# Attention of two layers: the input normalised and turned one step ahead, products interleaved with the transposes, one bias wait per layer

## The edit

The normalisation runs two tiles ahead in its statistics and one step ahead in its application; the input is turned and copied during the step before its scores. The scores of a step now come first on PE. Per chunk c the turned values, key products and turned probabilities follow one another, with the adding up one chunk behind; the value products come last. ScalarE and the ring of banks follow the new order. Layer 1's score chunks are 4, 6, 6 heads and no longer 6, 6, 4, so that the turned input has room in bank 0. Each layer's scaled bias (`ybias_n`) is made in its own stage, and ScalarE waits for that one alone.

```diff
         def ring_place(a, kind, c):
-            return "krvp".index(kind) * a.chunks + c
+            return 3 * a.chunks + c if kind == "v" else 3 * c + "rkp".index(kind)
...
+            def turn_input(n, u):
+                pe.wait_ge(s.xn, n + 1)
+                at_least(pe, s.shift, (n - 1) * C + 1)
+                pe.transpose(bank[0][:, 384:512], xn[:, u, :], ident[:, :]).then_inc(s.xt_ps, 1)
...
             def step(n, j):                                                   # PE
-                if within(n, 0, NB):
-                    pe.wait_ge(s.xn, n + 1)
-                    ...transpose of xn, then the key products of all chunks
...
+                    for c, (h, k) in enumerate(a.score_chunks):               # scores first
+                        at_least(pe, s.shift, (n - 1) * C + c + 1)
+                        pe.matmul(bank[c][:, 0:k * S2], xnT[:, u, 0:P], keys(a, q)[:, u, h:h + k, :]...)
+                for c in range(C):
+                    ...turn values c; key products c; turn probabilities c
+                    if c == 1 and within(n, 0, NB - 1):
+                        turn_input(n + 1, 1 - u)
+                    if c > 0 and within(n, 1, NB + 1):
+                        add_up(n, c - 1)
+                for c in range(C):
+                    ...value products c
+                    if c == 0 and within(n, 1, NB + 1):
+                        add_up(n, C - 1)
...
-            act.wait_ge(const.ybias, 2)
+            act.wait_ge(const.ybias, a.layer + 1)
...
             def step(n, j):                                                   # ScalarE
+                for c in range(C):
+                    ...copy turned values c; exp(n, u, c); copy keys c; copy turned probabilities c
+                    if c == 1 and within(n, 0, NB - 1):
+                        copy_input(n + 1, 1 - u)
+                ...copy values of all chunks
...
+            dve.wait_ge(a.load, 16 * 5)                                       # VectorE
+            dve.tensor_scalar(ybias_n[:, a.layer:a.layer + 1], ybias[:, a.layer:a.layer + 1],
+                              1.0 / a.product_chunks[0][1], None, ALU.mult).then_inc(const.ybias, 1)
             arrive(0, 0)
             ln_stats(dve, s, 0, 0, 1)
-            ln_apply(dve, s, 0, 0, 1, s.xt_ps)
-            if a.layer == 0:
-                for b in attn:
-                    dve.wait_ge(b.load, 16 * 5)
-                    dve.tensor_scalar(ybias_n[:, b.layer:b.layer + 1], ybias[:, b.layer:b.layer + 1], ...)
+            arrive(1, 1)
+            ln_stats(dve, s, 1, 1, 1)
+            ln_apply_one(dve, s, 0, 0)
...
             def step(n, u):                                                   # VectorE
+                ln_apply_one(dve, s, n + 1, 1 - u)
                 ...maxima and differences of the score chunks
-                ln_apply(dve, s, n + 1, 1 - u, 1, s.xt_ps)
+                arrive(n + 2, u); ln_stats(dve, s, n + 2, u, 1)               # was n + 1, ahead of the maxima
                 ...sums, reciprocal, probabilities, adding to x
...
-                Attention(1, 2, 16, ((0, 6), (6, 6), (12, 4)), ((0, 3), (3, 3), (6, 2)), ((0, 4), (4, 4), (8, 2)))]
+                Attention(1, 2, 16, ((0, 4), (4, 6), (10, 6)), ((0, 3), (3, 3), (6, 2)), ((0, 4), (4, 4), (8, 2)))]
```

More of the change, by code:

```diff
@@ L315, in ln_rstd, with ln_apply_one @@
             pool.tensor_tensor(rstd[:, u, 0:g], ve[:, u, 0:g], mhalf[:, 0:g], ALU.pow).then_inc(s.rstd, 1)
+        def ln_apply_one(dve, s, n, u):
+            dve.wait_ge(s.rstd, n + 1)
+            at_least(dve, s.xt_ps, n - 1)
+            dve.tensor_scalar(xn[:, u, :], tile(n), mv[:, u, 0, 0:1], rstd[:, u, 0:1], ALU.subtract, ALU.mult)\
+               .then_inc(s.xn, 1)
         def ln_apply(dve, s, n, u, g, transposed):
@@ L334, in __init__ @@
                 self.wide = sum(k for _, k in turn_chunks) * P
-                self.xt_chunk = next(c for c, (_, k) in enumerate(score_chunks) if k == 4)
                 self.load = (loads.attn0, loads.attn1)[layer]
@@ L471, in add_up @@
                     ins.then_inc(s.y_ps, 1)
+            turn_input(0, 0)
             def step(n, j):
@@ L476, in step @@
                 if within(n, 0, NB):
-                    pe.wait_ge(s.xn, n + 1)
[L479 to L485, removed]
+                    pe.wait_ge(s.xt_sb, n + 1)
+                    pe.wait_ge(s.t_sb, (n - u + 2) * C)
+                    for c, (h, k) in enumerate(a.score_chunks):
+                        at_least(pe, s.shift, (n - 1) * C + c + 1)
+                        pe.matmul(bank[c][:, 0:k * S2], xnT[:, u, 0:P],
+                                  keys(a, q)[:, u, h:h + k, :].rearrange("p h j -> p (h j)"),
+                                  start=True, stop=True).then_inc(s.s_ps, 1)
                 if within(n, 1, NB + 1):
                     pe.wait_ge(s.vt_sb, (n + u) * C)
-                    for c, (first, count) in enumerate(a.turn_chunks):
+                for c in range(C):
+                    h, k = a.product_chunks[c]
+                    first, count = a.turn_chunks[c]
+                    if within(n, 1, NB + 1):
                         ring_free(pe, a, n, "r", c)
@@ L495, in step @@
                         ins.then_inc(s.v_ps, 1)
[L496 to L504, removed]
+                    if within(n, 0, NB - 2):
+                        ring_free(pe, a, n, "k", c)
+                        products(pe, foldT, s.t_ps, n + 2 - u, ring(a, "k", c), u * a.heads // 2 + h, k)
+                    if within(n, 1, NB + 1):
+                        if c == 0:
+                            pe.wait_ge(s.probs, n)
                         ring_free(pe, a, n, "p", c)
@@ L509, in step @@
                         ins.then_inc(s.pt_ps, 1)
-                if within(n, 0, NB):
[L512 to L521, removed]
+                    if c == 1 and within(n, 0, NB - 1):
[3 more added lines that the diff above has]
+                for c in range(C):
+                    h, k = a.product_chunks[c]
+                    if within(n, 0, NB - 2):
+                        ring_free(pe, a, n, "v", c)
+                        products(pe, foldV, s.vt_ps, n + 2 - u, ring(a, "v", c), u * a.heads // 2 + h, k)
+                    if c == 0 and within(n, 1, NB + 1):
+                        add_up(n, C - 1)
             steps(pe, step, NB + 1, 4, 5, by=4)
@@ L539, in attn_act, with copy_input @@
                 copy_values(act, a, 0, bank[RING[(2 * j + 1) % 4]], h, k)
+            def copy_input(n, u):
+                act.wait_ge(s.xt_ps, n + 1)
+                at_least(act, s.s_ps, (n - 1) * C)
+                nc.scalar.copy(xnT[:, u, 0:P], bank[0][:, 384:512]).then_inc(s.xt_sb, 1)
             def exp(n, u, c):
@@ L545, in exp @@
                 nc.scalar.activation(e, e, ACT.Exp, scale=HD ** -0.5).then_inc(s.ex, 1)
+            copy_input(0, 0)
             def step(n, j):
                 u, q = j % 2, j // 2
[L549 to L559, removed]
+                for c in range(C):
+                    h, k = a.product_chunks[c]
+                    first, count = a.turn_chunks[c]
+                    if within(n, 1, NB + 1):
+                        if c == 0:
+                            at_least(act, s.y_ps, n - 1)
                         act.wait_ge(s.v_ps, (n - 1) * C + c + 1)
@@ L562, in step @@
                           .then_inc(s.v_sb, 1)
[L563 to L568, removed]
+                    if within(n, 0, NB):
+                        exp(n, u, c)
+                    if within(n, 0, NB - 2):
+                        act.wait_ge(s.t_ps, (n + 2) * C + c + 1)
+                        copy_keys(act, a, 1 - q, ring(a, "k", c), u * a.heads // 2 + h, k)
+                    if within(n, 1, NB + 1):
                         act.wait_ge(s.pt_ps, (n - 1) * C + c + 1)
@@ L571, in step @@
                           .then_inc(s.pt_sb, 1)
-                if within(n, 0, NB):
+                    if c == 1 and within(n, 0, NB - 1):
+                        copy_input(n + 1, 1 - u)
+                if within(n, 0, NB - 2):
                     for c in range(C):
-                        exp(n, u, c)
+                        h, k = a.product_chunks[c]
+                        act.wait_ge(s.vt_ps, (n + 2) * C + c + 1)
+                        copy_values(act, a, 1 - q, ring(a, "v", c), u * a.heads // 2 + h, k)
             steps(act, step, NB + 1, 4, 5, by=4)
@@ L603, in attn_pool @@
             ln_rstd(pool, s, 0, 0, 1)
+            ln_rstd(pool, s, 1, 1, 1)
             if a.layer:
                 gather(2, 0)
+                gather(3, 1)
             def step(n, u):
[L608 to L611, removed]
+                if within(n, 0, NB - 2):
+                    ln_rstd(pool, s, n + 2, u, 1)
+                if a.layer and within(n, 0, NB - 4):
+                    gather(n + 4, u)
             steps(pool, step, NB + 1, 2, 5)
@@ L629, in arrive @@
                     hold(dve, added, m + 1)
```

(24 more changed lines are left out.)

## The program it belongs to

```python
def attention(x, context, Wq, Wk, Wv, Wo, bo):       # layer 0: HEADS = 8, layer 1: HEADS = 16
    q, k, v = x @ Wq, context @ Wk, context @ Wv     # split into heads of 64
    scores = einsum('bhid,bhjd->bhij', q, k) * 64 ** -0.5
    out = einsum('bhij,bhjd->bhid', softmax(scores), v)
    return out.reshape(B, Sq, HEADS * 64) @ Wo + bo

x = x + attention0(layernorm(x), ctx_768, ...)
x = x + ffn0(layernorm(x), ...)                      # top 2 of 8 experts, with a capacity
x = x + attention1(layernorm(x), ctx_768, ...)
...
```

## The kernel as it stood

| what | before |
| --- | --- |
| time, median of 3 runs (lowest to highest) | 1752.08 us (1750.5 to 1752.94) |
| the profiled execution's own time, and its span | 1752.6 us, 1750.9 us |
| PE, DVE, ACT, POOL busy, share of the span | 77%, 51%, 41%, 21% |
| stretch 100 to 200 us (layer 0): PE, DVE, ACT busy of 100 us | 89.7, 69.4, 66.8 |
| stretch 600 to 700 us (layer 1): PE, DVE, ACT busy of 100 us | 97.4, 71.0, 67.9 |
| layer 0, one step, ACT: copies of the turned values, of the turned probabilities | 0.75 us, 0.75 us |
| PE's granted clock in both stretches | 1.00 |

### Profiler output for the unedited kernel

One profiled execution on the slowest core, in us unless ns is written; L12 is line 12 of the kernel. 1 busy time (PEld: TensorE's weight loads), 2 busy tenths in 40 slices (PEclk: granted clock), 3 DMA queues, 4 the chain that ended last, 5 costly groups with the idle time before them and its releaser, 6 DMA issues.

```text
span 1750.9 us, 26638 instructions
## 1 busy us (share of the span) xinstructions
PE 1342.7 (77%) x7807; PEld 1068.3 (61%) x7808; DVE 898.7 (51%) x2540; ACT 724.1 (41%) x1565; POOL 362.8 (21%) x545
## 2 busy tenths in 40 slices
PE   3898867009989999999977998772399874777679
PEld 3788857006768888888865666561166542555546
DVE  0666766000005667776774567575023335777653
ACT  1666642004425666666631333330133232444331
POOL 1111111760003222222210000223500181222110
PEclk9999985559999999999975899775599855888679
DMA  7000010112310000000030000010111110000001
GB/s 215 30 0 0 0 36 1 51 63 85 108 55 19 13 10 12 12 12 12 10 143 8 6 9 3 1 43 20 39 41 40 32 41 2 1 1 0 0 4 44
DMA packets 56146, 53.51 MB, mean 31 GB/s; under 512 B 12619, under 2 KB 46459, under 8 KB 55355
## 3 DMA queue, kind: packets, MB, share of 16 engines
q1 hardware_dynamic: 49947, 40.22, 7.6%
q0 software_dynamic: 6144, 12.60, 2.3%
HBM read 33.45 MB, written 19.33 MB: 30 GB/s over the span
## 4 chain that ended last, share of the span: by engine, by line
PE 53%; DVE 17%; issue 14%; POOL 10%; ACT 2%; DMA 2%; SPq 2%; DVEq 1%; POOLq 1%; ACTq 0%
PE bank L366 12%; POOL slots_x L1600 5%; DVE sb_top L653 5%; PE bank L1423 4%; PE bank L1879 4%; PE bank L1431 3%; PE bank L1780 3%; PE bank L1770 3%; PE bank L507 3%; PE bank L492 3%; PE bank L516 2%; PE bank L1897 2%; DVE sb_xn L321 2%; PE bank L1280 2%; POOL sb_xall L1613 1%
## 5 line engine op out<-in xcount | busy, mean ns | idle before, releaser
L366 PE MATMUL bank<-sb_ctxT,sb_fold 96*128 (+1 forms) x1536 | 231.6, 302 | 29.5 <-ACT sb_hid L377 19.8
L366 PEld LDWEIGHTS bank<-sb_ctxT,sb_fold 96*128 96x128 f32 x1536 | 215.5, 197 | 32.1 <-ACT sb_hid L377 20.1
L653 DVE TENSOR_REDUCE sb_top<-bank 128x4 f32<-128x308 f32 x160 | 85.8, 536 | 145.9 <-PE bank L516 145.9
L313 POOL TENSOR_TENSOR sb_ve<-sb_mv,sb_epss 128x1 f32<-128x1 f32 (+1 forms) x104 | 20.6, 198 | 574.7 <-DVE sb_mv L308 574.7
L545 ACT ACTIVATE sb_score<-sb_score 128x308 f32<-128x308 f32 x160 | 81.8, 511 | 122.8 <-DVE sb_score L655 122.8
L468 PEld LDWEIGHTS bank<-sb_work 128*128 128x128 f32 x960 | 119.1, 195 | 9.4 <-issue 0.8
L468 PE MATMUL bank<-sb_work 128*128 128x128 f32 x960 | 119.8, 278 | 0.4 <-issue 0.4
L1431 PEld LDWEIGHTS bank<-sb_w,sb_hid 128*128 128x128 f32 x704 | 89.2, 193 | 40.3 <-issue 26.3
L1828 DVE TENSOR_TENSOR sb_silu<-bank,sb_work 128x512 f32<-128x512 f32 x16 | 11.1, 691 | 198.3 <-PE bank L1780 198.3
L1423 PE MATMUL bank<-sb_xall,sb_w 128*128 (+1 forms) x224 | 110.3, 611 | 2.1 <-DVE sb_X L1985 1.2
L1600 POOL DMA_INDIRECT slots_x<-sb_xall,sb_work x96 | 92.4, 962 | 83.5 <-DVE sb_work L1682 29.4
(11 more groups left out here) (247 smaller groups left out, 2761.4 us busy)
## 6 DMA issues: line engine op xcount, KB each, us to landing
slots_x<-sb_w SPq DMA_DIRECT2D x4, 1024.0 KB, 14.6
sb_w<-in_L_w SPq DMA_DIRECT2D x16, 256.0 KB, 3.0
sb_score<-slots_x SPq DMA_DIRECT2D x16, 256.0 KB, 2.8
slots_y<-sb_silu SPq DMA_DIRECT2D x16, 256.0 KB, 2.3
sb_raw<-in_L_w SPq DMA_DIRECT2D x1, 4096.0 KB, 14.4
sb_score<-slots_x SPq DMA_DIRECT2D x39, 64.0 KB, 1.8
slots_y<-sb_silu SPq DMA_DIRECT2D x39, 64.0 KB, 1.6
sb_fold<-in_L_w SPq DMA_DIRECT2D x1, 2048.0 KB, 19.2
```

What stands on the lines that cost most here:

```text
L366: ins = pe.matmul(dst[:, 2 * i * S2:2 * (i + 1) * S2], fold_w[:, (h + i) * P:(h + i + 1) * P], ctxT[:, ds(first_seq * S2, 2 * S2)], start= ...
L653: dve.reduce_max(top[:, h:h + k], heads_of(bank[c][:, 0:k * S2]), AX.X).then_inc(s.top, 1)
```

## Forecast, written ahead of the run

The prediction took ScalarE's queue to bound layer 0's steps and PE's work layer 1's. Start 20, layer 0 9, layer 1 8 and last steps 1 summed to 38 us off, so 1714 us, range 1705 to 1725 us.

## Measured

Faster: a run takes 4.3% less time than it did.

The changed kernel took 1676.62 us (median of 4 runs, 1675.49 to 1676.85) against 1751.65 us before on the same chip: the ratio is 0.957, with a 95% interval of 0.9554 to 0.9587. That is 75.0 us less where 38 us were predicted, and outside the range. The profiled execution's span fell from 1750.9 to 1675.1 us, by 75.8 us.

A forecast was written before the change was run, and what follows sets the result against it.

The forecast's parts named there:

- The start: Start of the kernel: without the wait for layer 1's bias, ScalarE's copies start near 16.3 us; 20 us off.
- Layer 0's steps: Steady steps of layer 0's attention: from 6.28 us to about 6.0 us, limited by ScalarE's queue; 9 us over 31 steps.
- Layer 1's steps: Steady steps of layer 1's attention: from 11.29 us to 11.04 us, PE running through; 8 us over 31 steps.
- The first and last steps: Ends of the attention loops: only the last steps, which have no products, were priced, at perhaps 1 us gained.
- The named risk: Both layers' steps: PE waits for ScalarE each third, steps 7.1 and 13.2 us, kernel 1814 us; chance of slower 0.03.
- TensorE's clock in later stages: Later stages: a smaller risk that the granted clock, wavering between 0.5 and 0.9, moves by some us.

## Afterwards

### Why the prediction was wrong

The direction and two of the causes were right. The time was predicted as 1714 us (1705 to 1725) and came out at 1676.62 us; the gain was twice the predicted one. The main cause of the outcome is the normalisation one step ahead: PE no longer waits in each step for a normalised tile that VectorE made behind the maxima of the step before. Put alone into the kernel before, it took 40.8 us off the span (1711.66 us against 1753.37 us in the medians) and brought the steady steps from 6.36 and 11.34 us to 5.60 and 10.79 us, all but the same as in the changed kernel (5.56 and 10.81 us). Next come the bias wait, 22.7 us of span alone, and the reordering, about 12 to 17 us. Bias and normalisation alone took 23.8 and 41.7 us off the medians and 65.6 us together, so these parts add up. The 38 us that the prediction missed of the span's 75.8 us lie mainly in two of its terms, each short by over 13 us: layer 0's steps, and the first and last steps of both layers.

- **The start, predicted 20 us.** The reason was right: PE's 19.77 us and ScalarE's 23.82 us of waiting hung on the load of layer 1's bias. In the changed kernel the first scores moved from 46.95 to 24.53 us, 22.4 us, so the predicted term was 2.4 us short. With the bias part alone they moved to 26.26 us, by 20.7 us.
- **Layer 0's steps, predicted 9 us, measured 22.5 us: the step that failed.** The prediction set a limit of about 6.0 us a step by ScalarE's queue, from two exponentials, two key copies and four copies of turned tiles, 0.92 + 0.94 + 1.50 = 3.36 us laid end to end ahead of the second adding up. In the changed kernel those eight ran in 2.73 us, though their rows sum to 3.58 us, for in a queue a row begins before the one ahead of it has ended. The last copy ended at 105.17 us and PE took the adding up at 105.33 us without a wait, straight from its products. By the prediction's own sum with 2.73 us in place of 3.36 us the limit is 5.34 us, an estimate, and so just under PE's own work; the step fell to that work, 5.55 us. The step before was also read from a single one, 6.28 us, where the mean over 28 is 6.359 us; that is 0.08 us a step, or 2 us. And 6.28 us less the wait of 0.60 us is 5.68 us and not the 5.65 us stated for PE's work, which did not enter the sum. The Trainium skill, "Perfetto Trace Analysis", section "DVE / Act Engine Instruction", says that a row lasts until the write is acknowledged, while the next instruction may begin its prefetch once the first has finished executing. The trace agrees: ScalarE's rows of 0.40 to 0.49 us stand 0.26 to 0.37 us apart.
- **Layer 1's steps, predicted 8 us, measured 14.8 us.** The mechanism was right, the size was not. PE does run through. But the step before was read as 11.29 us from a single one, where the mean over 28 is 11.341 us, as each fourth took 11.5 us. And PE's work was put at 11.04 us by taking only the 0.25 us bracket off. Without the wait the turn costs 0.11 us for 0.16 us, and the adding up before it costs 2.23 us for 2.39 us, for without a wait the next row begins before this one's end. The steps came out at 10.79 us with the normalisation ahead alone and at 10.80 us in the changed kernel. Taking the wait away gained about twice its bracket here (0.53 us for 0.25 us), and 0.76 us for 0.60 us in layer 0 with the order kept.
- **The first and last steps, predicted 1 us, measured 3.9 us in layer 0 and 10.2 us in layer 1: the second step that failed.** The prediction priced them at next to nothing and read no row of them. In the kernel before, PE waited 2.48 us for the normalised tile in layer 1's first steps, and 1.81, 1.81 and 2.19 us for the probabilities in its last three. The first of these waits goes with the normalisation alone. The last ones do not: with bias and normalisation changed but the order kept they were 3.37, 1.64 and 1.94 us, and in the changed kernel only one of 0.96 us is left. This is what the reordering is worth. With bias and normalisation changed but the order kept, the kernel took 1691.06 us beside 1674.35 us for the whole change on one chip, at the same steady steps; of the 15.2 us between their two traces 12.2 us lie at the ends of the two layers.
- **The named risk, that interleaving makes PE wait for ScalarE, did not come.** It is the other way about: with the scores first and only the interleaving undone, the kernel took 1704.21 us and layer 0's steps 6.04 us, with PE waiting 0.55 us for a bank whose keys ScalarE had yet to copy. And with the input turned in its own step, right ahead of the scores, it took 1735.06 us and 6.62 us a step. The new order, as written here, needs both the interleaving and the early turn; the old order, which has products between turn and scores, needed neither and reached the same steady step once the normalised tile was early.
- **TensorE's clock in later stages** did not matter: 0.845 over the span in both, and everything outside the two attentions and the start gave 2.0 us.

Not settled: how the 12 to 17 us of the reordering divide between scores first and interleaving, as the interleaving was only undone inside the change and scores first never tried alone; and how much of layer 1's 0.53 us a step is owed to its new score chunks, which changed together with the normalisation. Layer 0, whose chunks stayed as they were, gained without them.

### What to carry to other kernels

When an engine runs back to back but for one small wait a step, take away first what feeds that wait, by making it one step earlier: here that alone gave the whole steady gain, and reordering the rest gave only the ends of the loops. Lay an engine's queue end to end by the distances between the starts of its rows and not by their lengths, and take the length of a step as a mean over many, with the turn of the loop in it. Price the first and last steps of a software pipeline on their own; with 32 steps in a layer they gave 14 of the 76 us here.

### What the runs showed of the hardware

- ScalarE's rows overlap in a full queue: in a steady step of layer 0 in the changed kernel, eight rows of 3.58 us in sum took 2.73 us.
- PE's rows do so too: the 20 matmuls of the adding up in layer 1 have a row of 2.39 us, and with the normalisation ahead alone the next matmul began 2.23 us after their start.
- In the kernel before, each fourth step of the loop took 6.54 us instead of 6.27 to 6.36 us in layer 0 and 11.5 instead of 11.26 to 11.34 us in layer 1, the loop having four steps in its body. With the normalisation ahead, and so no wait of PE, layer 0's steady steps were alike, 5.60 to 5.62 us. With the input turned in its own step, where PE waits for ScalarE, each fourth step was again the longest, 7.0 us for 6.4 to 6.7 us in layer 0. With the interleaving undone PE waits too, but the steps alternate between 5.8 and 6.3 us. So the turn of the loop lengthened a step only in kernels in which PE waited for another engine, and not in all of those.
- After the wait of 3.37 us in the last steps of layer 1, with bias and normalisation alone changed and the order kept, the granted clock of TensorE fell from 1.00 to 0.66 for the next 5 us (1 is 2.4 GHz, so part of them ran at 1.2 GHz), and the six score matmuls took 3.40 us for 2.24 us. Windows of that kernel (PE, PEld, DVE, ACT, POOL busy, granted clock, DMA share, GB/s):

```profile
814.00:818.00 4.00, 0.78 (x8) 0.54 (x5) 3.64 (x8) 1.39 (x4) 0.74 (x2) 1.00 0.00 0
818.00:823.00 5.00, 4.85 (x16) 3.39 (x17) 2.03 (x6) 1.90 (x4) 0.00 (x0) 0.66 0.00 0
823.00:830.00 7.00, 5.36 (x45) 4.93 (x44) 5.30 (x10) 3.78 (x9) 0.00 (x0) 1.00 0.00 0
```

In the changed kernel the clock was 1.00 from 806 to 827 us, over the end of that layer.
